# Mixture-of-experts stage: gate products with experts on partitions, biases spread by TensorE, later weights for the second tile, collection in the same block

**Profile.** How to read it: one execution, slowest core, us unless ns; L and a number is a source line. 1 busy time by engine, 2 the same in 40 slices (tenths; PEclk the granted TensorE clock), 3 DMA queues, 4 the chain that set the end, 5 groups by cost and what they waited for, 6 DMA issues and landing times. The chain is left out here.

```text
span 1760.1 us, 34382 instructions
## 1 busy us (share of the span) xinstructions
PE 1616.0 (92%) x9904; PEld 1418.7 (81%) x9904; DVE 1148.3 (65%) x2923; ACT 867.1 (49%) x2027; POOL 666.7 (38%) x678
## 2 busy tenths in 40 slices
PE   4899895999999799999999999999899986769988
PEld 3788674888887699999999999998788874557767
DVE  6444545999994388888888888886644524653663
ACT  2211113545543499999999999987111113521110
POOL 0122125556554255555555555553322204540000
PEclk9999997999999899999999999999899968979999
DMA  4511255344334478888888888886554448820112
GB/s 157 198 48 48 94 157 179 109 126 131 106 127 138 174 248 299 284 269 285 291 282 273 287 293 274 278 280 187 176 145 137 122 156 315 301 78 25 60 48 90
DMA packets 222129, 319.97 MB, mean 182 GB/s; under 512 B 19858, under 2 KB 164914, under 8 KB 219892
## 3 DMA queue, kind: packets, MB, share of 16 engines
q1 hardware_dynamic: 201156, 243.97, 42.6%
q0 software_dynamic: 20912, 75.25, 12.6%
HBM read 265.06 MB, written 54.02 MB: 181 GB/s over the span
## 5 line engine op out<-in xcount | busy, mean ns | idle before, releaser
L1277 POOL TENSOR_SCALAR a_pn<-a_pr,a_rc 128x544 f32<-128x544 f32 x256 | 195.9, 765 | 276.2 <-DVE a_rc L1401 272.9
L1459 PE MATMUL a_oo<-a_ptm,a_vb 128*128 128x128 f32 x2048 | 271.2, 275 | 3.2 <-DMA a_vb<-in_v_rows,a_vidx 1.2
L1459 PEld LDWEIGHTS a_oo<-a_ptm,a_vb 128*128 128x128 f32 x2048 | 253.2, 191 | 7.2 <-issue 5.5
L1392 DVE CUSTOM_DVE_ANT_0 a_sm<-a_sc,a_mask 128x544 f32<-128x544 f32 x256 | 185.4, 724 | 52.2 <-PE a_sc L122 46.7
L1328 ACT ACTIVATE a_pr<-a_sm,a_mx 128x544 f32<-128x544 f32 x256 | 192.2, 751 | 53.2 <-DVE a_mx L1392 50.6
L1374 DVE TENSOR_TENSOR a_kl<-a_kb,a_kh 128x544 fp32r<-128x544 f32 x256 | 186.0, 727 | 0.4 <-ACT a_kh L1311 0.4
L120 PE MATMUL a_sc<-a_kh,xh 128*128 128x256 f32 (+1 forms) x512 | 169.7, 331 | 10.2 <-DVE a_kl L1374 10.2
L120 PE MATMUL q_acc<-q_wh,xh 128*128 128x512 f32 x384 | 159.5, 415 | 9.7 <-POOL q_wl L956 9.3
L1311 ACT ACTIVATE a_kh<-a_kb 128x544 fp32r<-128x544 f32 x256 | 166.9, 653 | 0.0
L1445 PE MATMUL a_tpm<-ident_sb,a_pn 128*128 128x128 f32 x1024 | 153.9, 273 | 1.3 <-DVE a_ptn L1357 1.3
L122 PE MATMUL q_acc<-q_wh,xl 128*128 128x512 f32 x384 | 152.6, 397 | 0.0
(11 more groups left out here) (310 smaller groups left out, 3793.2 us busy)
## 6 DMA issues: line engine op xcount, KB each, us to landing
a_kb<-in_kT_pages SPq DMA_DIRECT2D x512, 128.0 KB, 4.5
qk_scr<-q_st SPq DMA_DIRECT2D x80, 256.0 KB, 2.3
gu_raw<-in_w_gu SPq DMA_DIRECT2D x33, 512.0 KB, 3.9
a_qk<-qk_scr SPq DMA_DIRECT2D x32, 512.0 KB, 6.1
o_scr<-a_ob SPq DMA_DIRECT2D x31, 512.0 KB
rope<-in_w_e SPq DMA_DIRECT2D x30, 512.0 KB, 5.9
q_raw<-in_w_qkv SPq DMA_DIRECT2D x12, 1024.0 KB, 5.3
slots_raw<-in_w_o SPq DMA_DIRECT2D x32, 256.0 KB, 2.7
```

Source lines behind the costliest of these rows:

```text
L1277: nc.gpsimd.tensor_scalar(pn[v][:], pr[v][:], rc[:, v:v + 1], 1.0, ALU.mult, ALU.mult).then_inc(normed, 1)
L1392: nc.vector.tensor_tensor_reduce(out=sm[v][:], in0=sc[v][:, SCORES], in1=mask[s][:], scale=-ATT_SCALE, scalar=3e38, op0=ALU.add, op1=ALU.m ...
L1459: nc.tensor.matmul(oo[:, v, :], vb[s][:, j, h * D:(h + 1) * D], ptm[u % 4][:, j, :], start=j == 0, stop=False)
```

**Timings so far.**

| what | value |
|---|---|
| time, median of three | 1762.86 us (1762.11 to 1763.69) |
| profiled execution | 1761.89 us, span 1760.1 us |
| granted TensorE clock over the span | 0.963 |
| TensorE busy | 1616.0 us (92%) |
| VectorE, ScalarE, GpSimd busy | 1148.3, 867.1, 666.7 us |

**Computes.**

```python
def _L1_ffn_ref(x, gate_w, gate_b, expert_w, expert_b):
    xf = x.reshape(-1, x.shape[-1])                     # 1024 tokens x 512
    gate_logits = xf @ gate_w.T + gate_b                # 8 experts
    gates = jax.nn.softmax(gate_logits, axis=-1)
    selected = jnp.argmax(gates, axis=-1)
    out = jnp.zeros((xf.shape[0], expert_w.shape[1]), dtype=xf.dtype)
    for j in range(expert_w.shape[0]):
        yj = xf @ expert_w[j].T + expert_b[j]           # 512 x 512 each
        out = out + jnp.where((selected == j)[:, None], yj, 0.0)
    return out.reshape(*orig_shape[:-1], expert_w.shape[1])
...
x = x + _L1_ffn_ref(_L1_cond_ref(...), L1_ffn_gate_w, L1_ffn_gate_b, L1_ffn_expert_w, L1_ffn_expert_b)
```

**Patch.**

1. The gate products swap their operands: the gate weights (8 columns) are the stationary side and 512 tokens at a time are the moving side, so that the sums lie with experts on 8 partitions; ScalarE copies each half out, and TensorE turns the eight pieces of 8 x 128 back. Six token tiles are turned before the wait for the gate weights.
2. The biases come as two rows of 8 KB; TensorE multiplies a row of ones with each of the eight pieces of 512, and ScalarE copies the sums to the bias tile, which now lies in the room of the folded weights. The 2 MB broadcast is gone. The bias matmuls stand behind the fold and ahead of the first turned rows.
3. The weights of the second tile are asked for behind the rows of the tiles 0 and 1 and not ahead of the scatter.
4. Collection moves into the block of the loop: GpSimd itself waits for the stores and then gathers. The collected rows lie in the room of the raw expert weights.

```diff
--- before.py
+++ after.py
@@ -1540,13 +1540,14 @@
     def stage(self, c, slots):
 
         self.a = slots.raw[1].rearrange("p (k c) -> p k c", k=KT)
-        self.fa = c.sb("lr_fa", [P, KT, 2 * P])
-        self.wb = c.sb("lr_wb", [P, KT + 2, H])
+        self.room = c.sb("lr_in", [P, EXPERTS * H])
+        self.fa = self.room[:, 0:KT * 2 * P].rearrange("p (k c) -> p k c", k=KT)
+        self.wb = self.room[:, KT * 2 * P:].rearrange("p (k c) -> p k c", k=KT + 2)
         self.mixed = c.sb("lr_mixed", [P, 2, P])
         self.fold_in = c.sem("lr_fold_in")
 
     def load(self, sp, d):
-        for dst, name in ((self.a, "w2_a"), (self.fa[:], "w2_fa"), (self.wb[:], "w2_wb")):
+        for dst, name in ((self.a, "w2_a"), (self.fa, "w2_fa"), (self.wb, "w2_wb")):
             sp.dma_start(dst, d[name]).then_inc(self.fold_in, 16)
 
     def stage_parts(self, c):
@@ -1573,7 +1574,7 @@
         return tuple(x[n][:].rearrange("p (k c) -> p k c", k=k_tiles) for x in (self.hi, self.lo))
 
 
-def expert_phase(nc, d, g, xt, slot_of, tile_expert, x_slots, y_slots, slots, lr, probs):
+def expert_phase(nc, d, g, xt, slot_of, tile_expert, x_slots, y_slots, slots, spare, lr, probs):
 
 
 
@@ -1593,8 +1594,9 @@
         tiles = c.sb("r_tiles", [P, E])
         px = [c.ps(f"r_px{n}", [P, KT, P]) for n in range(2)]
         pz = c.ps("r_pz", [P, TT, E])
+        z_t = spare[0:E, 0:TOK]
         p_rank = c.ps("r_rank", [P, 2, TT, E])
-        p_fold = c.ps("r_fold", [P, H])
+        p_fold, p_two = c.ps("r_fold", [P, H]), c.ps("r_two", [P, 2, H])
 
 
 
@@ -1605,16 +1607,28 @@
         raw = [room[:, n * W:(n + 1) * W] for n in range(2)]
         wh, wl = ([c.sb(f"e_w{x}{n}", [P, W], F32R) for n in range(2)] for x in ("h", "l"))
         zero = slots.raw[0]
-        bias = xt[:].rearrange("p t f -> p (t f)")
-        y = [lr.fa[:].rearrange("p k c -> p (k c)")[:, n * H:(n + 1) * H] for n in range(2)]
+        bias = lr.room
+        y = [xt[:, n, :] for n in range(2)]
+        BIAS_ROWS = (P // 4, P // 2)
         xh, xl = ([part[n].rearrange("p (k s) -> p k s", k=KT) for n in range(2)] for part in (slots.hi, slots.lo))
-        py = [c.ps(f"e_py{n}", [P, H]) for n in range(2)]
-        tiles_known = c.sem("route_tiles_known")
+        py = [p_two[:, n, :] for n in range(2)]
+        pz_t = p_two[0:E]
+        tiles_known, broad, spread = c.sem("route_tiles_known"), c.sem("expert_bias_broad"), c.sem("expert_bias_spread")
         e_w_in = [[c.sem(f"expert_w_in{n}_{h}") for h in range(2)] for n in range(2)]
         e_x_in, e_stored = ([c.sem(f"expert_{x}{n}") for n in range(2)] for x in ("x_in", "stored"))
         e_bias_in, e_gate, e_w_hi, e_w_lo, e_w_lo_g, e_turned, e_x_hi, e_x_lo, e_done, e_y_done = (
             c.sem(f"expert_{n}") for n in ("bias_in", "gate", "w_hi", "w_lo", "w_lo_gpsimd", "turned", "x_hi", "x_lo", "done", "y_done"))
 
+
+        resid, g_xh, g_xl = g["resid"], g["xh"], g["xl"]
+        y_rows = room.rearrange("p (t f) -> p t f", t=TT)
+        c_y_in = [c.sem(f"collect_y_in{n}") for n in range(TT)]
+        c_turned, c_added, c_x_hi, c_x_lo_even, c_x_lo_odd = (c.sem(f"collect_{n}") for n in ("turned", "added", "hi", "lo_even", "lo_odd"))
+
+        def low_part_of(eng, t):
+            cols = slice(t * P, (t + 1) * P)
+            return eng.tensor_tensor(g_xl[:, :, cols], resid[:, :, cols], f32(g_xh[:, :, cols]), ALU.subtract)
+
         def expert_of(engine, t):
             return nc.values_load_multi_w_load_instructions(
                 tile_expert[0:1, at(t)], engines=[engine], min_val=0, max_val=EXPERTS - 1,
@@ -1622,7 +1636,7 @@
 
         w_in, link, logits, chosen, ranked, placed, scattered, zero_set, x_zeroed = (
             c.sem(f"route_{n}") for n in ("w_in", "chain", "logits", "chosen", "ranked", "placed", "scattered", "zero_set", "x_zeroed"))
-        turned, x_even, x_odd = (c.sem(f"route_{n}") for n in ("turned", "x_even", "x_odd"))
+        turned, x_even, x_odd, products, moved = (c.sem(f"route_{n}") for n in ("turned", "x_even", "x_odd", "products", "moved"))
         mixing, weighted, folding, fold_hi, fold_lo = (
             c.sem(f"route_{n}") for n in ("mixing", "weighted", "folding", "fold_hi", "fold_lo"))
         with nc.Block() as block:
@@ -1633,6 +1647,9 @@
                 sp.dma_start(before[:], d["before"]).then_inc(w_in, 16)
                 sp.dma_start(tile_no[:], d["tile_no"]).then_inc(w_in, 16)
 
+                for n, row in enumerate(BIAS_ROWS):
+                    half = d["L1_ffn_expert_b"][n * (E // 2):(n + 1) * (E // 2), :].rearrange("(o e) f -> o (e f)", o=1)
+                    sp.dma_start(spare[row:row + 1, 0:E // 2 * H], half).then_inc(e_bias_in, 16)
                 sp.wait_ge(zero_set, 1)
                 sp.dma_start(x_slots.rearrange("(j p) f -> p j f", p=P),
                              zero.rearrange("p (o f) -> p o f", o=1).to_broadcast([P, SLOT_TILES, H])).then_inc(x_zeroed, 16)
@@ -1657,15 +1674,17 @@
 
                 sp.wait_ge(x_zeroed, 16)
                 sp.wait_ge(tiles_known, 1)
-                for t in range(2):
+                def weights_of(t):
                     expert = expert_of(mybir.EngineType.SP, t)
                     for h in range(2):
                         weights(t, t, expert, h)
+
+                weights_of(0)
                 sp.wait_ge(scattered, 16 * TT)
                 rows(0, 0)
                 sp.wait_ge(folding, 1)
                 rows(1, 1)
-                sp.dma_start(bias, d["L1_ffn_expert_b"].rearrange("(o e) f -> o (e f)", o=1).to_broadcast([P, EXPERTS * H])).then_inc(e_bias_in, 16)
+                weights_of(1)
                 run_steps(sp, SLOT_TILES, 2, load)
                 for u in range(2):
                     sp.wait_ge(e_stored[u], 16 * ((SLOT_TILES + 1 - u) // 2))
@@ -1679,20 +1698,29 @@
                         last = nc.tensor.transpose(px[t % 2][:, k, :], xt[:, t, k * P:(k + 1) * P], g["ident"][:])
                     last.then_inc(turned, 1)
 
-                def gate(t):
-                    pe.wait_ge(x_odd if t % 2 else x_even, t // 2 + 1)
+                def gate(half):
+                    pe.wait_ge(x_even, TT // 4 * (half + 1))
+                    pe.wait_ge(x_odd, TT // 4 * (half + 1))
+                    cols = slice(half * HALF, (half + 1) * HALF)
                     for k in range(KT):
-                        last = nc.tensor.matmul(pz[:, t, :], x_t[:, k, t * P:(t + 1) * P], gw[:, k, :], start=k == 0, stop=k == KT - 1)
+                        last = nc.tensor.matmul(pz_t[:, half, :], gw[:, k, :], x_t[:, k, cols], start=k == 0, stop=k == KT - 1)
+                    last.then_inc(products, 1)
+
+                def turn_back(half):
+                    pe.wait_ge(moved, half + 1)
+                    for t in range(half * TT // 2, (half + 1) * TT // 2):
+                        last = nc.tensor.transpose(pz[:, t, :], z_t[:, t * P:(t + 1) * P], g["ident"][0:E, 0:E])
                     return last
 
-                turn(0)
-                turn(1)
+                for t in range(TT - 2):
+                    turn(t)
                 pe.wait_ge(w_in, 64)
-                for t in range(TT):
-                    if t + 2 < TT:
-                        turn(t + 2)
-                    last = gate(t)
-                last.then_inc(logits, 1)
+                gate(0)
+                for t in range(TT - 2, TT):
+                    turn(t)
+                gate(1)
+                turn_back(0)
+                turn_back(1).then_inc(logits, 1)
                 pe.wait_ge(chosen, 1)
                 nc.tensor.matmul(p_rank[:, 0].rearrange("p t e -> p (t e)"), before[:], sel[:].rearrange("p t e -> p (t e)"), start=True, stop=True)
                 nc.tensor.matmul(p_rank[:, 1].rearrange("p t e -> p (t e)"), ones[:], sel[:].rearrange("p t e -> p (t e)"),
@@ -1709,6 +1737,14 @@
                     last = nc.tensor.matmul(p_fold[:], lr.mixed[:, j, :], lr.wb[:, KT + j, :], start=False, stop=j == 1)
                 last.then_inc(folding, 1)
 
+                pe.wait_ge(e_bias_in, 32)
+                for e in range(E):
+                    row, at_col = BIAS_ROWS[e // (E // 2)], e % (E // 2) * H
+                    if e >= 2:
+                        pe.wait_ge(spread, e - 1)
+                    nc.tensor.matmul(py[e % 2], ones[row:row + 1, :], spare[row:row + 1, at_col:at_col + H], start=True, stop=True).then_inc(broad, 1)
+                pe.wait_ge(spread, E)
+
                 def product(t, u):
                     pe.wait_ge(e_x_lo, t + 1)
                     if not early(t, 2):
@@ -1718,7 +1754,7 @@
                         if k % 2 == 0:
                             pe.wait_ge(e_w_lo, t * 2 + (k // 2 + 1))
                             pe.wait_ge(e_w_lo_g, t * 2 + (k // 2 + 1))
-                        last = three_passes(nc, py[u][:], xh[u][:, k, :], xl[u][:, k, :], wh[u][:, cols], wl[u][:, cols], k == 0, k == KT - 1)
```

(51 more changed lines are left out.)

**Effect.** The kernel needs nearly the same time, 0.13% less.

The changed kernel takes 1760.28 us (median of 20 runs, 1756.61 to 1764.96); the kernel before, timed beside it, takes 1763.04 us. The ratio is 0.9987, with a 95% interval of 0.9981 to 0.9993: faster by 0.13%, some 2 to 3 us where 8 were forecast. The profiled execution has a span of 1757.9 us.

What follows compares the result with a forecast made beforehand. The prediction took the stage as a chain, each part hanging on the one before: gate 4.5 - biases 1 + loop 2.5 + scatter 0.7 + collection 1.2 = about 8 us, giving 1755 us, range 1749 to 1762.

Steps and rivals of the forecast that it cites:

- bias spreads: TensorE between fold and first rows: 16 records, 7 us at full clock, behind the fold while rows are awaited; charged 1 us.
- how the change could lose: Gate and first transposes: clock stays half, gate gains nothing, 13.7 us of bias matmuls delay transposes 4 us; 1764 us, slower 0.06.
- The gate: Gate sums at the stage's start: first half's products mostly at half clock, second's at full; logits 4.5 us earlier.
- a scatter without a rival: Scatter ahead of the first rows: it loses a rival transfer, worth 0.7 us.
- The expert loop: Fifteen expert tiles: 2 MB broadcast goes, 1 MB of tile 1's weights comes; net 3.3 us, counted as 2.5 us.
- The collection: Stage's end: GpSimd's first gather no longer waits for the joint end, counted as 1.2 us.

**Why the prediction was wrong.**

**Main cause: the bias spreads stand in front of the first rows and take 13 us instead of 7.** The prediction took TensorE's 16 records that spread the biases at the full clock, 7 us, put them behind the fold under the 9.6 us in which TensorE had waited for the first token rows, and charged 1 us. Both the cover and the length failed. In the changed kernel the spreads ran from 1455.0 to 1468.0, twelve of the sixteen records at half clock (0.51 granted over 1458.1 to 1468.1), while the rows had been asked for at 1455.1. Without the spreads TensorE turned the first rows 10.6 us earlier, the next layer began 10.3 us earlier, and the kernel took 1751.4 us instead of 1760.3. That is the step that failed: a term charged 1 us was worth 10.

How the 10.6 us divide can be estimated from the run in which the spreads used all 128 rows and stayed at the full clock. There 9.5 us went by from the first spread to the first turned rows, a stop of 1.35 us included, against 13.7 in the changed kernel: about 4 us are the price of the half clock. The other 6.5 would be there at the full clock too, because the cover was gone. The change brought the request of the rows 10.5 us forward and the fold's end only 3.6, and without spreads the rows were turned 2.9 us after their request; TensorE had about 3 us left to wait and not 9.6 (4.7 us in the run without spreads, whose fold was 1.7 us shorter).

**Why at half clock.** The prediction named 13.7 us as the price of the spreads at half clock, but only in its account of how the change could lose, together with a gate that stays at half clock too. The two turned out apart. The gate's products (eight stationary columns, 128 rows) ran at the full clock throughout, 3.6 us for each half; in the run with 128-row spreads, where the turns before them were held up, the clock was 0.62 over the first 2.5 us of them and 1.00 after that. The spreads (128 stationary columns, one row) began at the full clock, and it fell while they ran. Two runs part the reasons: with the same records over 128 rows instead of one, the granted clock stayed at 1.00 through a stop of 1.35 us (1756.3 us for the kernel); with one row, but ScalarE's copies moved forward so that TensorE never stopped, the clock still fell from 1.00 to 0.50 within the spreads (1759.3 us). The Trainium skill ("TensorE: Matmul & The Clock Gate", Part 1) says that the slower clock is the default and that activity releases it; in the spreads the trace does not bear that out for busy time as the profile counts it, since 9.87 busy us of 10.00 went with a clock of 0.51. The same page of the Trainium skill ("Why this matters for your kernels") says that one matmul with 32 contraction rows takes as long as one with 128; the trace agrees as far as it goes, since at the full clock records with one row and with 128 rows both followed each other every 0.43 us. The run with 128 rows widened the stationary and the streamed side together, and no number of rows between one and 128 was tried.

**The gate: right way, more than forecast, and off the path at the end.** The prediction had the logits 4.5 us earlier, with the products partly at half clock; measured were 7.5 us, all at the full one. Routing and scatter followed. Between the first scatter and the request of the first rows another 2.9 us were saved, where the prediction counted 0.7 for a scatter without a rival: a scatter landed after a median of 5.0 us instead of 7.1. That this comes from tile 1's weights, which no longer run beside it, was not tried alone. So the first rows were asked for 10.5 us earlier. But by then TensorE was no longer waiting for the rows. It was at the spreads, which follow the fold, and the fold had itself waited 4.6 us for its weights. So 10.5 us were won on one chain, and the other chain decided: counted from the stage's start, the first rows were turned 0.3 us later than before. That the time still lies inside the range given owes nothing to this part of the prediction: twice the forecast gain was won here and all of it lost again.

**The expert loop: right, 3.7 us for 2.5.** The prediction weighed the 2 MB broadcast of the biases that goes against the 1 MB of tile 1's weights that comes in its place. From the first turned rows to the last store the loop took 68.3 us instead of 72.0. Putting the broadcast back, behind tile 1's weights, made it 74.1 us, 5.5 more than with no biases at all, near the 6.6 us that 2 MB take at the 318 GB/s of the loop before. That kernel took 1756.4 us, ratio 0.9948 to the kernel before, against 0.9987 for the change as it stands: of the two ways to bring the biases, the one that the change dropped was the cheaper one here. Spreads over 128 rows, at 1756.3 us, were no slower than the broadcast.

**The collection: wrong, about nothing for 1.2 us.** The prediction counted 1.2 us for taking away the joint end of the loop's block ahead of the first gather. The last store to the first gather did shrink, from 4.2 to 2.55 us. But the last store to the next layer's first product went from 23.5 to 23.8 us. The block's end took it back: GpSimd's drain, which starts with its last low part, lasted 3.91 us instead of 2.03, so that TensorE sat 5.64 us instead of 3.74 before the next layer. Before, GpSimd had drained for 3.26 us at the joint end as well; without that end the drain that was left got longer. What makes it longer was not tried.

The sum in the traces: 0.3 us lost up to the first rows, 3.7 won in the loop, 0.2 lost at the end, about 3.1 us, and 2 to 3 us in the timing, where the prediction's sum was 8.

**What to carry to other kernels.**

When a change speeds up one of two chains that meet, follow the other one to the meeting point as well: here the fold and what was put behind it, not the rows, set the start of the loop. Work that replaces a transfer should stand where its engine will still wait after the change; TensorE's 9.6 us of waiting for rows were there before it, but the change itself took most of them away. And price a run of matmuls with one contraction row at the half clock until a trace shows otherwise; few stationary columns alone did not cost the clock here.

**What the runs showed of the hardware that was not expected.**

Sixteen fp32 records that stream one row by 512 columns to 128 stationary columns let the granted clock fall from 1.00 to 0.50, with TensorE shown as busy all the time; sixteen that stream 128 rows kept it at 1.00. Sixteen with 128 rows and only eight stationary columns kept it at the full level too, and in one run it came back during the first of them (0.62 over 2.5 us, then 1.00).

Eight records of the fold, 512 columns each, took 5.41 us in the changed kernel, the first four of them near half clock, and 3.70 us where only ScalarE's later copies had been reordered, though the same 16 smaller records over 3.78 us stood ahead of them in both. So the same work took 1.7 us more in one execution than in the other, as the clock rose during it and not ahead of it; no run tells what set the moment.

GpSimd's drain at a block's end took 3.91 us behind stores, scatter and gathers in one block, and 2.03 us where the gathers had a block to themselves.
